# A two-layer network on one core: the engines' instruction order, the finish's segments, and twelve buffers for expert weights

### What is the reference?

```python
def attn_layer(x, Wqkv, qs, ksc, Wo):          # six times, each followed by the GLU below
    q, k, v = split_heads(shift_tokens(x) @ Wqkv)
    q, k = l2norm(q) * qs, l2norm(k) * ksc
    q = q * cos * scale + rotate_half(q) * sin * scale
    k = k * cos / scale + rotate_half(k) * sin / scale
    sim = where(mask, -big, einsum('bhwie,bhwje->bhwij', bq, look(bk)) * QK_SCALE)
    out = einsum('bhwij,bhwje->bhwie', softmax(sim), look(bv))
    return out.reshape(b, n, INNER) @ Wo

def ffn_layer(x, g, bln, W1, b1, W2, b2):
    a, gate = split(layernorm(x) * g + bln) @ W1 + b1
    return a * gelu(gate) @ W2 + b2

def experts(x):                                 # layer 0
    gates = one_hot(argmax(probs)) * probs
    y = relu(x @ W1[e] + b1[e]) @ W2[e] + b2[e] # only the chosen expert counts
```

### What does the change do?

Each engine's loop has another order of its stages, with other lags: TensorE projects a tick later (`X - 1`), scores at lag 3 and weighs at lag 5; VectorE softens at lag 3; GpSimd scales three parts of a tile within the tile's own tick. The finish's segments have other numbers, and the output of the down projection (`w2`) takes a bank of the ring instead of the one apart. `ENDS` equals `SEGS`, so it changes nothing by itself. The experts' weights have twelve places: four buffers, and eight parts of the attention's buffers that are still free then; nine items are loaded before the tokens are sorted, and one semaphore serves three items. The diff, without the lines that only replace `AT["last"] + n` by a name (the four reordered loops are those of TensorE, ScalarE, GpSimd and VectorE):

```diff
 VW, FILL = 4, 3
+
+WSLOTS, WSHARE, WAHEAD = 12, 3, 9
 
...
             b1_item = eb("b1_item", [P, ITEMS, FFC])
-            wb1 = [eb(f"wb1_{i}", [P, FF]) for i in range(4)]
-            wb2 = [eb(f"wb2_{i}", [P, FFC * D]) for i in range(4)]
+            wb = [eb(f"wb{i}", [P, FF + FFC * D]) for i in range(4)]
             xsT = [eb(f"xsT{i}", [P, TOKENS]) for i in range(2)]
...
             prob2T = [eb(f"prob2T{i}", [P, TILES, 2, P]) for i in range(2)]
+
+            wide = [buf[:, :, :].rearrange("p h t -> p (h t)") for buf in (q2T, k2T, v2)]
+            rooms = [buf[:, :] for buf in wb] + [buf[:, i * (FF + FFC * D):(i + 1) * (FF + FFC * D)] for buf in wide
+                                                 for i in range(buf.shape[1] // (FF + FFC * D))]
+            wb1, wb2 = [room[:, 0:FF] for room in rooms], [room[:, FF:FF + FFC * D] for room in rooms]
 
...
                     e.wait_ge(*early_freed(before))
-                    e.wait_ge(wt_in[j % 4], 32 * (j // 4 + 1))
+                    if j % WSHARE == 0:
+                        e.wait_ge(wt_in[j // WSHARE % 4], 32 * WSHARE * (j // WSLOTS + 1))
                     e.wait_ge(S.xsT_copied, j // TILES + 1)
                     for c in range(FFC):
-                        ins = mm(e, proj[bank][:, c * P:(c + 1) * P], wb1[j % 4][:, c * P:(c + 1) * P],
+                        ins = mm(e, proj[bank][:, c * P:(c + 1) * P], wb1[j % WSLOTS][:, c * P:(c + 1) * P],
                                  xsT[j // TILES % 2][:, j % TILES * P:(j % TILES + 1) * P])
...
                     for c in range(FFC):
-                        ins = mm(e, scores[j % 2][:, 0:D], hb[j % 2][:, c, :], wb2[j % 4][:, c * D:(c + 1) * D],
+                        ins = mm(e, scores[j % 2][:, 0:D], hb[j % 2][:, c, :], wb2[j % WSLOTS][:, c * D:(c + 1) * D],
                                  start=c == 0, stop=c == FFC - 1)
...
             def weights(j):
-                if j >= 4:
-                    e.wait_ge(S.down_mm, j - 3)
+                done = wt_in[j // WSHARE % 4]
+                if j >= WSLOTS:
+                    e.wait_ge(S.down_mm, j - WSLOTS + 1)
                 owner_of = e.value_load(ids[0:1, j:j + 1], min_val=0, max_val=EXPERTS - 1)
-                e.dma_start(wb1[j % 4][:, :], io["w1"][:, bass.DynSlice(owner_of, 1), :].rearrange("p e f -> p (e f)")
-                            ).then_inc(wt_in[j % 4], 16)
-                e.dma_start(wb2[j % 4][:, :], io["w2"][:, bass.DynSlice(owner_of, 1), :, :].rearrange(
-                    "p e c d -> p (e c d)")).then_inc(wt_in[j % 4], 16)
+                e.dma_start(wb1[j % WSLOTS], io["w1"][:, bass.DynSlice(owner_of, 1), :].rearrange("p e f -> p (e f)")
+                            ).then_inc(done, 16)
+                e.dma_start(wb2[j % WSLOTS], io["w2"][:, bass.DynSlice(owner_of, 1), :, :].rearrange(
+                    "p e c d -> p (e c d)")).then_inc(done, 16)
 
...
             e.wait_ge(S.ids_dve, 1)
-            for j in range(3):
+            e.wait_ge(S.xs_zero, 16)
+            for j in range(WAHEAD):
                 weights(j)
             e.wait_ge(S.sorted_out, 16 * SEQS * TILES)
             rows(0)
             rows(1)
-            for j in range(3, ITEMS):
-                if j % TILES == 3 and j // TILES >= 2:
-                    results(j // TILES - 2)
+            for j in range(WAHEAD, WSLOTS):
                 weights(j)
-                if j % TILES == 1 and j // TILES + 1 < QUADS and j // TILES >= 1:
-                    rows(j // TILES + 1)
-            results(QUADS - 2)
+            for k in range(ITEMS):
+                g = k // TILES
+                if k % TILES == 1 and g + 2 < QUADS:
+                    rows(g + 2)
+                if k + WSLOTS < ITEMS:
+                    weights(k + WSLOTS)
+                if k % TILES == 2 and g:
+                    results(g - 1)
             results(QUADS - 1)
...
         FINISH_LAG, SCORE_PIECES = 8, 2
-        RING_TICK = (("finish", 0, 0), ("rot", 1, 2), ("qk", 3, 1), ("prob", 0, 4), ("rot", 2, 2), ("finish", 1, 0),
-                             ("rot", 3, 2), ("prob", 1, 4), ("qk", 0, 0), ("qk", 1, 0), ("v", 0, 0), ("qk", 2, 0),
-                             ("finish", 2, 0), ("finish", 3, 0), ("v", 1, 0), ("rot", 0, 1))
-        SLOW = ("wo", "xft", "xnT", "w1b", "w2", "last")
-
-        AT = dict(wo0=0, wo1=1, wo2=1, wo3=1, res=0, xf=2, xft=6, xcp=7, bn0=11, bn1=15, agg=15, nmr=16, app=22, xnT=24,
-                  xnTc=26, w10=26, w11=27, w12=27, gelu=27, w1b0=26, w1b1=27, w1b2=28, hT0=26, hT1=26, hT2=27, w2=29, x=29, last=34)
+        RING_TICK = (("rot", 3, 3), ("qk", 0, 1), ("rot", 0, 2), ("rot", 1, 2), ("finish", 0, 0), ("qk", 1, 1),
+                             ("v", 1, 1), ("qk", 2, 1), ("qk", 3, 1), ("finish", 1, 0), ("finish", 2, 0), ("prob", 0, 4),
+                             ("finish", 3, 0), ("rot", 2, 2), ("prob", 1, 4), ("v", 0, 0))
+        SLOW = ("wo", "xft", "xnT", "w1b", "last")
+
+        SEGS = dict(wo0=3, wo1=3, wo2=3, wo3=5, res=2, xf=3, xft=11, xcp=12, bn0=9, bn1=13, agg=15, nmr=16, app=21, xnT=26,
+                     xnTc=25, w10=29, w11=29, w12=30, gelu=29, w1b0=29, w1b1=31, w1b2=32, hT0=25, hT1=27, hT2=28,
+                     w2=35, x=30, last=38, fbn=42, fnmr=46, fapp=50, out=51)
+
+        ENDS = dict(SEGS)
         LAST = BATCHES - SEQS
         PARTS = (2, 3, 0, 1)
-        LAST_TICK = TILES * (BATCHES - 1) + FINISH_LAG + (AT["last"] + 13) // 4 + 1
+        LAST_TICK = TILES * (BATCHES - 1) + FINISH_LAG + ENDS["out"] // 4 + 1
 
...
             for X in range(LAST_TICK):
+                at(rotate, X - 3, 3)
+                at(project, X - 1, 0)
+                at(weigh, X - 5, 0)
+                at(rotate, X - 2, 0)
+                at(rotate, X - 2, 1)
                 ending(finish, X, 0)
-                at(rotate, X - 2, 1)
+                at(weigh, X - 5, 1)
+                at(project, X - 1, 1)
+                at(project_v, X - 1, 1)
+                at(project, X - 1, 2)
+                at(score, X - 3, 0)
                 at(project, X - 1, 3)
+                ending(finish, X, 1)
+                ending(finish, X, 2)
                 at(probabilities, X - 4, 0)
+                at(score, X - 3, 1)
+                ending(finish, X, 3)
                 at(rotate, X - 2, 2)
-                ending(finish, X, 1)
-                at(weigh, X - 4, 0)
-                at(rotate, X - 2, 3)
                 at(probabilities, X - 4, 1)
-                at(project, X, 0)
-                at(score, X - 2, 0)
-                at(project, X, 1)
                 at(project_v, X, 0)
-                at(project, X, 2)
-                at(weigh, X - 4, 1)
-                at(score, X - 2, 1)
-                ending(finish, X, 2)
-                ending(finish, X, 3)
-                at(project_v, X, 1)
-                at(rotate, X - 1, 0)
 
...
                 ending(finish, X, 0)
+                ending(finish, X, 1)
                 at(copy_prob, X - 4, 0)
+                ending(finish, X, 2)
                 at(copy_rot, X - 2, 2)
+                at(copy_prob, X - 4, 1)
+                at(copy_rot, X - 2, 3)
+                ending(finish, X, 3)
+                at(copy_v, X, 0)
+                at(square, X, 0)
+                at(copy_out, X - 4, 0)
                 at(exp, X - 3, 0)
-                at(copy_rot, X - 2, 3)
-                at(copy_out, X - 4, 0)
-                ending(finish, X, 1)
-                at(square, X, 0)
-                at(copy_prob, X - 4, 1)
-                at(square, X, 1)
-                ending(finish, X, 2)
-                at(square, X, 2)
-                at(copy_out, X - 4, 1)
-                at(copy_v, X, 0)
-                ending(finish, X, 3)
-                at(copy_v, X, 1)
                 at(copy_rot, X - 1, 0)
                 at(copy_rot, X - 1, 1)
+                at(square, X, 1)
+                at(copy_out, X - 4, 1)
+                at(copy_v, X, 1)
+                at(square, X, 2)
 
...
             for X in range(LAST_TICK):
-                at(unit, X - 2, 2)
-                at(rotated, X - 1, 1)
-                at(unit, X - 2, 3)
-                at(rotated, X - 1, 2)
-                at(unit, X - 1, 0)
-                at(rotated, X - 1, 3)
                 at(rotated, X, 0)
-                at(unit, X - 1, 1)
                 at(normed, X - 3, 0)
+                at(rotated, X, 1)
+                at(rotated, X, 2)
+                at(unit, X - 1, 3)
+                at(unit, X, 0)
+                at(unit, X, 1)
+                at(unit, X, 2)
+                at(rotated, X, 3)
 
...
                     tables(X // (SEQS * TILES))
+                at(soften, X - 3, 0)
+                at(products, X, 0)
+                at(row_sums, X - 3, 0)
                 ending(finish, X, 0)
                 fill()
-                at(products, X, 0)
                 at(products, X, 1)
+                at(products, X, 2)
```

(14 more changed lines are left out.)

### What does the profiler show before the change?

One profiled execution on the slowest core, in us unless ns is written; L12 is line 12 of the kernel. 1 busy time (PEld: TensorE's weight loads), 2 busy tenths in 40 slices (PEclk: granted clock), 3 DMA queues, 4 the chain that ended last, 5 costly groups with the idle time before them and its releaser, 6 DMA issues.

```text
span 2332.9 us, 77184 instructions
## 1 busy us (share of the span) xinstructions
PE 2052.1 (88%) x32120; PEld 1285.8 (55%) x32120; DVE 1710.3 (73%) x4331; ACT 1238.5 (53%) x2343; POOL 1294.5 (55%) x1151
## 2 busy tenths in 40 slices
PE   5545898798679999999999999999999999999985
PEld 2345556566445555556555555655555555555652
DVE  3512556556478988878888888888888888887863
ACT  3223444345245566656666666655666656666652
POOL 2120655555366766665665757556666655666630
PEclk8668999999899999999999999999999999999998
DMA  3046000000344344335334353434433454343321
GB/s 112 5 153 187 5 1 6 5 1 1 114 112 118 107 105 109 99 92 166 95 97 110 98 156 95 116 96 134 122 88 108 105 147 108 93 107 100 102 61 32
DMA packets 120025, 214.02 MB, mean 92 GB/s; under 512 B 13304, under 2 KB 32128, under 8 KB 118528
## 3 DMA queue, kind: packets, MB, share of 16 engines
q1 hardware_dynamic: 118656, 206.99, 32.4%
q0 software_dynamic: 1024, 2.10, 0.3%
HBM read 139.59 MB, written 56.89 MB: 84 GB/s over the span
## 4 chain that ended last, share of the span: by engine, by line
PE 56%; DVE 18%; issue 8%; POOL 8%; ACT 4%; DMA 4%; SPq 1%; DVEq 0%; ACTq 0%; POOLq 0%
PE ring L343 20%; PE sc L343 10%; PE ring L346 8%; PE av L343 8%; PE slow L343 8%; POOL rot L1652 2%; DVE sums L1733 2%; DVE rot L1718 2%; DMA xs<-xT 2%; POOL rot L1639 2%; DVE n L1722 1%; DVE sinp L1711 1%; DMA vd<-va 1%; POOL prod L983 1%; PE slow L346 1%
## 5 line engine op out<-in xcount | busy, mean ns | idle before, releaser
L1639 POOL TENSOR_TENSOR rot<-rot,rn 128x512 f32<-128x512 f32 x384 | 401.2, 1045 | 565.5 <-DVE rn L509 565.5
L343 PE MATMUL ring<-wl,xs 128*128 128x512 f32 x1152 | 593.0, 619 | 38.9 <-DMA xs<-xT 19.5
L1652 POOL TENSOR_TENSOR rot<-rot,sinp 128x512 f32<-128x512 f32 x384 | 485.5, 1273 | 29.8 <-DVE rot L1718 29.3
L1512 ACT ACTIVATE sq<-ring 128x512 f32<-128x512 f32 x384 | 229.2, 597 | 265.0 <-PE ring L343 263.8
L1711 DVE TENSOR_TENSOR sinp<-ring,table 128x512 f32<-128x512 f32 x384 | 263.5, 686 | 128.8 <-ACT sq L1512 75.5
L343 PEld LDWEIGHTS ring<-wl,xs 128*128 128x128 f32 x1152 | 188.6, 192 | 179.2 <-issue 99.7
L343 PEld LDWEIGHTS av<-probT,vw 64*64 64x64 f32 x12288 | 200.2, 135 | 141.5 <-issue 139.1
L1718 DVE TENSOR_TENSOR rot<-ring,table 128x512 f32<-128x512 f32 x384 | 261.0, 680 | 0.0
L1722 DVE TENSOR_REDUCE n<-sq 128x8 f32<-128x512 f32 x384 | 259.2, 675 | 0.0
L343 PE MATMUL av<-probT,vw 64*64 64x32 f32 x12288 | 221.2, 220 | 25.1 <-issue 23.3
L346 PE MATMUL ring<-ident,rot 128*128 128x128 f32 x1536 | 232.0, 277 | 4.0 <-DVE rot L1718 3.0
(11 more groups left out here) (216 smaller groups left out, 3224.5 us busy)
## 6 DMA issues: line engine op xcount, KB each, us to landing
vw<-vd SPq DMA_DIRECT2D x384, 256.0 KB, 4.7
vd<-va SPq DMA_DIRECT2D x96, 512.0 KB, 2.7
wb<-in_w SPq DMA_DIRECT2D x48, 256.0 KB, 3.5
wl<-in_wl SPq DMA_DIRECT2D x6, 1536.0 KB, 8.4
wl<-in_wl SPq DMA_DIRECT2D x6, 576.0 KB, 9.5
wl<-in_wl SPq DMA_DIRECT2D x24, 128.0 KB, 9.4
xs<-xT SPq DMA_DIRECT2D x24, 128.0 KB, 5.2
xf<-xT SPq DMA_DIRECT2D x24, 128.0 KB, 4.6
```

The lines of the kernel that those rows point to most:

```text
L343: return e.matmul(out, lhsT, rhs, start=start, stop=stop, skip_group_check=True)
L1512: e.activation(sq[k % 2][:, :, :], src, ACT.Square).then_inc(S.square_act, 1)
L1639: e.tensor_tensor(x[:, :, :], x[:, :, :], rn[n % 3][:, PARTS[i] * 8:(PARTS[i] + 1) * 8].unsqueeze(2).to_broadcast([P, 8, DL]), ALU.mult).t ...
L1652: e.tensor_tensor(rot[k % 8][:, :, :], rot[k % 8][:, :, :], sinp[k % 2][:, :, :], ALU.add).then_inc(S.rot_pool, 1)
```

### What were the times without the change?

| | us |
|---|---|
| median of 3 runs (2335.46 to 2340.38) | 2338.09 |
| the profiled execution | 2334.78 |
| its span | 2332.9 |
| TensorE / VectorE / GpSimd / ScalarE busy | 2052.1 / 1710.3 / 1294.5 / 1238.5 |
| in 1200 to 1500 us: TensorE / VectorE / GpSimd / ScalarE busy | 289.82 / 259.59 / 190.57 / 183.23 |
| one product of VectorE (L1711, L1718) and its sum of squares (L1722), mean ns | 686, 680, 675 |
| one small step of VectorE's root chain (L495), mean ns | 192 |
| in 600 to 700 us (start of the main part): TensorE / VectorE busy | 67.08 / 67.44 |

### What was predicted before the run?

TensorE was taken to bound the attention loop, so only its idle time could be won: 2338 - 12 (loop waits) + 2 (finish), with a few us for issue gaps that prove to be waits, gives 2325 us, range 2292 to 2355 us.

### Did it help?

Faster: a run takes 1.3% less time than it did.

The changed kernel takes 2309.86 us against 2336.81 us on the same chip, a ratio of 0.9869 (95% interval 0.9847 to 0.9892): 27 us faster by the medians, where 13 us were forecast. A ratio in this text is an estimate with an interval and not the quotient of two medians (here 0.9885, inside the interval). The profiled execution's span fell by 22.6 us, from 2332.9 to 2310.3 us.

What follows compares the result with a forecast made beforehand.

Steps and rivals of the forecast that it cites:

- The sign: Whole kernel: faster by over 0.2% at 0.58, within 0.2% at 0.12, slower by over 0.2% at 0.30.
- the experts' weights cost little: Experts' stage: 17.6 us of TensorE's idle time end on ScalarE's activation, which stays; only 4.9 us on nothing shown.
- the twelve places net to zero: Experts' stage: twelve buffers win 4.9 us at most, offset by delayed sorted rows; net zero.
- The delay of the first sorted rows: Experts' stage: nine items' weights ahead in the same queue can delay the first sorted rows by 2 to 4 us.
- the shifted copy and VectorE's waits: Attention loop: TensorE's 7.8 + 3.2 us idle in 1000 to 2200 us, 15 us over the loop; about 12 won.
- its loop start at 680 us: Attention layers: 96 tiles run from about 680 to 2270 us, a loop of 1,590 us bounded by TensorE.
- the value projection release the copy: Attention loop: in the new order a projection stands a whole tick after the value projection that releases the shifted copy.
- Gaps that end on nothing shown: TensorE, 1000 to 2200 us: 18.6 + 14.9 us put down to many small matmuls, which stay; some may be waits.
- The way to the other side: Loop: GpSimd and VectorE, about 13 us a tile plus finish work, pass 16.6 us; 2375 us; slower at 0.30.
- fill and drain: Last batches' finish: one tick more between projection and weighing costs perhaps 2 us.

### Why was the prediction wrong in size?

**The sign was right; 13 us were forecast and 27 us measured** (2336.81 to 2309.86 us, ratio 0.9869, interval 0.9847 to 0.9892). The main cause has two parts: twelve places for the experts' weights, which shortened the experts' stage from 60.5 to 49.3 us, and the wait for the shifted copy of a batch's input, which the new order took off TensorE's path. In the old order, the twelve places and an earlier issue of that copy, without any reordering of the engines, took the kernel from 2337.63 to 2312.21 us (0.9894, interval 0.9861 to 0.9927).

**The step that failed: that the experts' weights cost little, at most 4.9 us, and that the twelve places net to zero. They won 11.2 us of the stage.** It rested on a row that put 17.6 us of TensorE's idle time down to ScalarE's activation. The row adds the idle time ahead of matmuls (7.3 us) and ahead of weight loads (10.4 us), which overlap, and it names the wrong cause. ScalarE had been done for a microsecond when item 14's up-projection started, and the up-projections started 0.1 us after the landing of their weights (173.0 and 173.1, 182.8 and 182.9, 195.7 and 195.8 us). With four places a weight transfer starts only when the item four back is finished, and takes 2.8 to 5.3 us to land, so the 24 items came every 2.5 us (60.5 / 24) instead of every 2.1 us. With four places put back in the changed kernel (three items loaded ahead of the sort, one semaphore for each) the stage took 60.3 us; with the twelve places alone in the old kernel it took 49.3 us and the kernel 2329.34 instead of 2343.85 us (0.9948, interval 0.9928 to 0.9967).

**The delay of the first sorted rows, forecast at 2 to 4 us, did not appear.** From the end of the last scatter to the landing of the first rows it was 2.9 us in both kernels: the nine items' weights had landed at 144.0 us, before the rows were asked for at 145.8 us. The head start even helps: with three items ahead of the sort the nine others stood in front of the third group of rows, and the stage took 54.0 us.

**The loop: about 12 us were forecast from the shifted copy and VectorE's waits; the trace shows 16.2 us over 19 batches (the fifth to the twenty-third), less 3.0 us over the first four.** The net of 13.2 us is near the forecast, in part by luck, as it is made up otherwise. The copy's wait did go: TensorE's idle time on it fell from 7.8 to 0.3 us in 1000 to 2200 us. With the copy issued earlier in the transfer queue, and nothing else changed, the kernel took 2327.44 instead of 2343.85 us (0.9923, interval 0.9907 to 0.994), and its trace is 9 us shorter from the first product on, 4.5 us of it in the first four batches: TensorE's idle time on the copy fell there from 11.6 to 6.2 us (600 to 720 us), and the forecast let its loop start at 680 us. The way there was not quite the one forecast: the forecast has the value projection release the copy, but in the new order the copy leaves when VectorE has finished the previous layer's output, 7.2 us after ScalarE's last copy of the values, and it lands 0.1 to 2.0 us before it is needed. The part on VectorE was wrong: TensorE's waits for its second product went from 3.2 + 0.9 to 4.8 us.

**Gaps that end on nothing shown: 18.6 + 14.9 us were taken to stay, and 16.3 us of 33.5 remained.** Yet this was not what paid: with the twelve places and the copy ahead of the values' store in the old order these gaps were 37.5 us, and the kernel took 2312.21 us; the whole change, with the copy moved likewise, had 22.5 us of them and took 2312.94 us on the same chip. The granted clock points to where most of the gain went. Over the same 19 batches of these two kernels TensorE was idle 37.2 us in the new order against 46.6 us, but busy 1257.0 us against 1246.1 us. Its clock stood at the lower of its two levels (1.2 GHz) for 20.5 us of the new order and never in the old, and at that level a projection of 128x512 took 1.06 us instead of 0.59 us. The busy time grew by 10.9 us; some 9 us of it come from the lower level, an estimate from the 20.5 us and the two durations. Each of the five falls came after a gap of 1.3 to 2.1 us in TensorE's work, though not every such gap was followed by one. The granted clock of all four runs agrees: 0.948 to 0.951 in the new order, 0.955 to 0.957 in the old. The change itself, without the moved copy, has 17.1 us at the lower level in these batches against 6.8 us before. That the gaps of the new order cause the falls was not tested by a run.

**The way to the other side, GpSimd and VectorE as the loop, did not come about.** The forecast had put the time of a tile at 16.6 us and feared that the chain of GpSimd and VectorE, some 13 us a tile, would pass it with other work. A tile took 17.1 us before and 16.9 us after, and the chain fits; it shows only as 0.35 us about once a batch. The finish cost 0.3 us, where 2 us were forecast for fill and drain: 158.9 and 159.2 us from the last batch's first product to the end. The start of the loop gave back 0.9 to 3.0 us in three traces with the new order.

### What carries over to other kernels?

When a row says that an engine waited for another, set the end of the named engine beside the start of the waiting one; if they lie apart, look for a transfer's landing, above all where a place in a buffer is freed and filled again in a ring. A transfer that the next stage needs belongs ahead of what is needed later in the same queue: two moved lines won about as much here as a new order on four engines. Fewer idle gaps are not time won until the granted clock is set beside them. Price the parts of a change apart before its largest part gets the credit.

### What did the runs show that was not expected?

Most of the idle time in gaps that end on nothing shown points to the supply of instructions. Of the kernel before, 1000 to 2200 us, 64 such gaps are over 0.25 us. Counting every instruction of TensorE's queue, semaphore waits too, 30 of them (21.1 us) stand at place 194 or 195 of a block of 256 instructions, most of them amid the small score and weighing matmuls, which use up 128 instructions in some 1.1 us. The other 34 (11.8 us) are regular gaps of 0.35 us at other places; the new order has none of them, and what they were stays open. In the kernel after, all 12 gaps over 0.25 us (16.1 us) stand at place 194 or 195. The Trainium skill's page Runtime: NRT & Kernel Launch, section "Instruction fetch mechanics", says that instructions are fetched in blocks of 256 and that crossing into the next is mostly hidden. The trace agrees on the 256; hidden it is not where such matmuls stand together, with gaps of up to 1.5 us before the change and 2.6 us after it. No run varied the fetch, so the cause is argued from the places alone.
